# Last routed layer: f16 pairs of the weights, a token table, results stored to their rows

## The diff under test

The matrices of the last routed layer are split into f16 pairs while the layer before runs: for each of its experts the change loads one expert's f32 matrices, takes their largest values, scales and splits them and stores the pairs in DRAM. The expansion pairs (8 MB) and the output biases are loaded to SBUF at the start of the last attention; the reduction pairs (1 MB for an expert) are loaded for each tile through a ring of three buffers. A table in DRAM holds a row for each token: the normalised row, the residual row (stored in the attention's projection stage) and the token's weight. The routing now computes, for each place in the sorted list, the token that stands there; places without a token repeat one of the expert's tokens. Each tile gathers its rows of the table (ring of seven buffers), and its results, already weighted and added to the residual, are scattered to the rows of the output. The combining stage is gone, and so are one of two DRAM lists of sorted rows and its zeroing.

```diff
+            if routed is not None:
+                routed.store_rows(sp, env, added)
...
+    def load_expansion(self, sp):
+        sp.dma_start(self.w1[:], self.dram[0].rearrange("e p n -> p e n")).then_inc(self.w1_loaded, 16)
+        sp.dma_start(self.b2[:], self.w("b2").partition_broadcast(P)).then_inc(self.b2_loaded, 16)
+
+    def store_rows(self, sp, env, added):
+        by_tile = self.rows.rearrange("(t p) r -> p t r", p=P)
+        for g in range(TILES // 4):
+            sp.wait_ge(added, 4 * (g + 1))
+            sp.dma_start(by_tile[:, 4 * g:4 * g + 4, D:2 * D], env.x[:, 4 * g:4 * g + 4, :]).then_inc(self.x_stored, 16)
...
+    def load(self, pool, e):
+        if e:
+            pool.wait_ge(self.split_done, 2 * e)
+        pool.dma_start(self.raw[0][:].rearrange("p (c f) -> p c f", c=DC), self.w("w1")[e].rearrange("(c p) f -> p c f", p=P)).then_inc(self.loaded, 16)
+        pool.dma_start(self.raw[1][:].rearrange("p (c d) -> p c d", c=FC), self.w("w2")[e].rearrange("(c p) d -> p c d", p=P)).then_inc(self.loaded, 16)
+
+    def reduce_tops(self, pool, e):
+        pool.wait_ge(self.topped, 3 * e + 3)
+        if e:
+            pool.wait_ge(self.sized, PairWeights.SIZES * e)
+        self.nc.gpsimd.partition_all_reduce(self.amax[:], self.top[:], P, RMAX).then_inc(self.reduced, 1)
+
+    def store(self, pool, e):
+        for k in range(2):
+            pool.wait_ge(self.split_done, 2 * e + k + 1)
+            pool.dma_start(self.dram[k][e], self.pair[k][:].rearrange("p a n -> p (a n)")).then_inc(self.stored, 16)
+
+    def largest(self, dve, e, k):
+        nc = self.nc
+        if k == 0:
+            dve.wait_ge(self.loaded, 32 * e + 32)
+        if k < 2:
+            nc.vector.tensor_reduce(self.top[:, k:k + 1], self.raw[k][:], AX_X, ALU.max, apply_absolute_value=True).then_inc(self.topped, 1)
+        else:
+            nc.vector.tensor_reduce(self.top[:, 2:3], self.b1[:, bass.ds(e, 1), :].rearrange("p a c -> p (a c)"), AX_X, ALU.max,
+                                    apply_absolute_value=True).then_inc(self.topped, 1)
...
+    def halve(self, act, e, k):
+        if k == 0:
+            act.wait_ge(self.sized, PairWeights.SIZES * e + PairWeights.SIZES)
+            act.wait_ge(self.pair_free, e + 1)
+        self.nc.scalar.activation(self.pair[k][:, 0, :], self.raw[k][:], ACT.Identity, scale=self.down[:, k:k + 1]).then_inc(self.halved, 1)
+
+    def split(self, dve, e, k):
+        dve.wait_ge(self.halved, 2 * e + (k + 1))
+        self.nc.vector.scalar_tensor_tensor(self.pair[k][:, 1, :], self.raw[k][:], self.down[:, k:k + 1], self.pair[k][:, 0, :],
+                                            ALU.mult, ALU.subtract).then_inc(self.split_done, 1)
+
+
+ROW = 2 * D + 1
+XS_RING, W2_RING = 7, 3
...
+def gather_rows(nc, pool, r, j):
+    k = j % XS_RING
+    nc.gpsimd.indirect_dma_start(r["xs"][:, k, :], None, r["rows"],
+                                 bass.IndirectOffsetOnAxis(ap=r["ids"][:, j:j + 1], axis=0)).then_inc(r["xs_loaded"][k], 16)
+
+
+def load_reduction(nc, sp, pairs, r, j):
+    k = j % W2_RING
+    e = sp.value_load(r["expert_of"][0:1, j:j + 1], min_val=0, max_val=E - 1)
+    sp.dma_start(r["w2"][:, k, :], pairs.dram[1][bass.ds(e, 1)].rearrange("a p n -> p (a n)")).then_inc(r["w2_loaded"][k], 16)
...
+        sp.dma_start(gate[:], w("gate_w").rearrange("(c p) e -> p c e", p=P)).then_inc(gate_loaded, 16)
+        for g in range(TILES // 4):
+            sp.wait_ge(normed, 4 * (g + 1))
+            sp.dma_start(by_tile[:, 4 * g:4 * g + 4, 0:D], xn[:, 4 * g:4 * g + 4, :]).then_inc(rows_stored, 16)
+        sp.wait_ge(weighted, 1)
+        sp.dma_start(by_tile[:, :, 2 * D:2 * D + 1], weight[:].unsqueeze(2), allow_slow_non_contiguous=True).then_inc(w_stored, 16)
+        sp.wait_ge(expert_ready, 1)
+        for j in range(W2_RING):
+            load_reduction(nc, sp, pairs, r, j)
...
+        pool.wait_ge(pairs.x_stored, 16 * (TILES // 4))
+        pool.wait_ge(rows_stored, 16 * (TILES // 4))
+        pool.wait_ge(w_stored, 16)
+        pool.wait_ge(ids_ready, 1)
+        for j in range(XS_RING):
+            gather_rows(nc, pool, r, j)
...
+        tt(final[:], place[:], tot_ps[:, 0:E].unsqueeze(1).to_broadcast([P, TILES, E]), ALU.is_equal)
+        tt(final[:], final[:], hot[:], ALU.mult)
+        tt(final[:], final[:], over_e(token), ALU.mult)
+        nc.vector.tensor_reduce(last_token[:], final[:].rearrange("p t e -> p e t"), AX_X, ALU.max).then_inc(final_ready, 1)
...
+        nc.vector.tensor_copy(r["expert_of"][:], tile_expert[:]).then_inc(expert_ready, 1)
...
+        step(nc.vector.tensor_copy(found[:], inv_ps[:, 0:NT]))
+        step(nc.vector.scalar_tensor_tensor(found[:], inv_ps[:, NT:2 * NT], float(P), found[:], ALU.mult, ALU.add))
+        ts(empty[:], found[:], 0.5, None, ALU.is_lt)
+        tt(empty[:], empty[:], fill[:], ALU.mult)
+        nc.vector.scalar_tensor_tensor(r["ids"][:], empty[:], -1.0, found[:], ALU.add, ALU.add).then_inc(ids_ready, 1)
+
+        for table, out in ((pairs.h_scale, r["h_in"]), (pairs.h_down, r["h_down"]), (pairs.y_scale, r["y_back"])):
+            tt(product[:], mine[:], table[:].unsqueeze(1).to_broadcast([P, NT, E]), ALU.mult)
+            reduce(out[:], product[:], ALU.add)
...
+    @block.sync
+    def _(sp):
+        for j in range(W2_RING, NT):
+            sp.wait_ge(y_done, j - W2_RING + 1)
+            load_reduction(nc, sp, pairs, r, j)
+
+    @block.gpsimd
+    def _(pool):
+        for j in range(NT):
+            if j:
+                pool.wait_ge(ys_stored[(j - 1) % 2], 16 * ((j + 1) // 2))
+            pool.wait_ge(y_evac, j + 1)
+            nc.gpsimd.indirect_dma_start(out, bass.IndirectOffsetOnAxis(ap=r["ids"][:, j:j + 1], axis=0),
+                                         ys[:, j % 2, :], None).then_inc(ys_stored[j % 2], 16)
+            if j + XS_RING < NT:
+                gather_rows(nc, pool, r, j + XS_RING)
+        pool.wait_ge(ys_stored[0], 16 * ((NT + 1) // 2))
+        pool.wait_ge(ys_stored[1], 16 * (NT // 2))
+
+    @block.tensor
+    def _(pe):
+        def turn(j):
+            u, k = j % 2, j % XS_RING
+            pe.wait_ge(r["xs_loaded"][k], 16 * (j // XS_RING + 1))
+            if j >= 2:
+                pe.wait_ge(x_high, j - 1)
+                pe.wait_ge(x_low, j - 1)
+            for c in range(DC):
+                last = nc.tensor.transpose(x_ps[:, u, c * P:(c + 1) * P], r["xs"][:, k, c * P:(c + 1) * P], env.ident[:])
+            last.then_inc(x_turned, 1)
+
+        def expand(j):
+            u = j % 2
+            pe.wait_ge(w_copied, j + 1)
+            pe.wait_ge(x_high, j + 1)
+            pe.wait_ge(x_low, j + 1)
+            if j >= 2:
+                pe.wait_ge(h_made, HALVES * (j - 1))
+            for f in range(FC):
+                for c in range(DC):
+                    for m, (a, b) in enumerate(PAIRS_OF_HALVES):
+                        last = nc.tensor.matmul(h_ps[:, u, f * P:(f + 1) * P], w1[:, u, a, c, f * P:(f + 1) * P], x16[:, u, b, c, :],
+                                                start=c == 0 and m == 0, stop=c == DC - 1 and m == 2)
+                if f % FH == FH - 1:
+                    last.then_inc(h_done, 1)
+
+        def reduce(j):
+            u, k = j % 2, j % W2_RING
+            pe.wait_ge(r["w2_loaded"][k], 16 * (j // W2_RING + 1))
+            if j >= 2:
+                pe.wait_ge(y_evac, j - 1)
+            for f in range(FC):
+                if f % FH == 0:
+                    pe.wait_ge(h_low, HALVES * j + f // FH + 1)
+                for m, (a, b) in enumerate(PAIRS_OF_HALVES):
+                    last = nc.tensor.matmul(y_ps[:, u, 0:D], hT[:, u, a, f, :], w2[:, k, b, f, :],
+                                            start=f == 0 and m == 0, stop=f == FC - 1 and m == 2)
+            last.then_inc(y_done, 1)
+
+        turn(0)
+        turn(1)
+        expand(0)
+        for j in range(NT):
+            if j + 2 < NT:
+                turn(j + 2)
+            if j + 1 < NT:
+                expand(j + 1)
+            reduce(j)
+
+    @block.scalar
+    def _(act):
+        def keep_x(j):
+            u = j % 2
+            act.wait_ge(x_turned, j + 1)
+            if j >= 2:
+                act.wait_ge(h_done, HALVES * (j - 1))
+            nc.scalar.activation(x16[:, u, 0], turned(u), ACT.Identity, scale=XN_SCALE).then_inc(x_high, 1)
+
+        def keep_h(j):
+            u = j % 2
+            e = act.value_load(r["expert_of"][0:1, j:j + 1], min_val=0, max_val=E - 1)
+            if j >= 2:
+                act.wait_ge(y_done, j - 1)
+                act.wait_ge(h_low, HALVES * (j - 1))
+            for s in range(HALVES):
+                act.wait_ge(h_done, HALVES * j + s + 1)
+                for f in range(FC)[part(s)]:
+                    made = nc.scalar.activation(h32[:, u, f, :], h_ps[:, u, f * P:(f + 1) * P], func,
+                                                bias=pairs.b1[:, bass.ds(e, 1), f], scale=r["h_in"][:, j:j + 1])
```

(194 more changed lines are left out.)

190 lines of the change are left out of this document (188 added, 2 removed).

## What the kernel has to compute

```python
# x: (2, 1024, 256); four layers, each x + attention(layernorm(x)), then x + ffn(layernorm(x)); the last one:
x = x + _L3_xattn_ref(_layernorm(x, axis=-1), ctx_1024, ctx_1024, mask_Bx1xSxS2_ik1, fside_Bx16xSxS2_0, ...)
x = x + _L3_ffn_ref(_layernorm(x, axis=-1), L3_ffn_gate_w, L3_ffn_w1, L3_ffn_b1, L3_ffn_w2, L3_ffn_b2)

def _L3_ffn_ref(x, gate_w, w1, b1, w2, b2):        # w1: (8, 256, 1024), w2: (8, 1024, 256)
    x_flat = x.reshape(-1, D)                      # 2048 tokens of 256
    router_probs = jax.nn.softmax(x_flat @ gate_w, axis=-1)
    expert_idx = jnp.argmax(router_probs, axis=-1)
    expert_w = jnp.take_along_axis(router_probs, expert_idx[:, None], axis=1)[:, 0]
    out = jnp.zeros_like(x_flat)
    for e in range(NUM_EXPERTS):
        h = jax.nn.gelu(x_flat @ w1[e] + b1[e], approximate=False)
        y = h @ w2[e] + b2[e]
        sel = expert_idx == e
        out = out + jnp.where(sel, expert_w, 0.0)[:, None] * y
    return out.reshape(Bb, Ss, D)
```

## Where the time went without the edit

| what | us |
|---|---|
| median of 3 runs | 3391.13 (3390.62 to 3391.66) |
| the profiled execution's own time | 3388.76 |
| its span | 3387.2 |
| PE busy in the span | 2920.6 (86%) |
| DVE busy in the span | 2081.2 (61%) |
| ACT busy in the span | 1898.3 (56%) |
| POOL busy in the span | 1309.0 (39%) |

### One profiled run, no edit

How to read it: one execution, slowest core, us unless ns; L and a number is a source line. 1 busy time by engine, 2 the same in 40 slices (tenths; PEclk the granted TensorE clock), 3 DMA queues, 4 the chain that set the end, 5 groups by cost and what they waited for, 6 DMA issues and landing times. The chain is left out here.

```text
span 3387.2 us, 67815 instructions
## 1 busy us (share of the span) xinstructions
PE 2920.6 (86%) x26424; PEld 2022.7 (60%) x26425; DVE 2081.2 (61%) x3113; ACT 1898.3 (56%) x2879; POOL 1309.0 (39%) x944
## 2 busy tenths in 40 slices
PE   6769998746979998979998597979999999998596
PEld 3246665424536666446667596766666666667595
DVE  6968887577968883968873223855444444466222
ACT  3448886283658884658884012855555555466131
POOL 2249998020248884148883213810000000055212
PEclk8979998877979999989998798979999999998698
DMA  4611111200022220022222412011000000052512
GB/s 140 230 57 55 54 56 59 91 13 13 1 56 54 57 48 15 1 60 54 54 48 105 153 37 52 2 51 30 26 26 26 26 26 1 1 117 68 213 36 70
DMA packets 218051, 193.17 MB, mean 57 GB/s; under 512 B 126837, under 2 KB 176866, under 8 KB 216738
## 3 DMA queue, kind: packets, MB, share of 16 engines
q1 hardware_dynamic: 210247, 172.30, 17.6%
q0 software_dynamic: 5280, 14.42, 1.3%
q10 hardware_dynamic: 2233, 2.39, 0.2%
HBM read 112.72 MB, written 39.00 MB: 45 GB/s over the span
## 5 line engine op out<-in xcount | busy, mean ns | idle before, releaser
L2667 POOL TENSOR_TENSOR lta_p_lo<-lta_p,lta_p_hi 128x1024 f16<-128x1024 f32 x256 | 538.7, 2131 | 214.7 <-DVE lta_p_hi L2790 214.7
L2862 ACT ACTIVATE lta_p<-lta_banks,lw_gmax 128x512 f32<-128x512 f32 x512 | 323.7, 682 | 110.2 <-PE lta_banks L2705 106.8
L2773 DVE TENSOR_REDUCE lta_s_ps<-lta_s_ps 128x1 f32<-128x1101 f32 x240 | 314.0, 1308 | 102.2 <-PE lta_s_ps L2683 102.2
L3964 PE MATMUL m_y_ps<-m_w,m_hT 128*128 128x256 f16 x3072 | 357.4, 273 | 2.3 <-DVE m_hT L4122 2.3
L3952 PE MATMUL m_h_ps<-m_x,m_w 128*128 128x512 f16 x1536 | 353.2, 380 | 3.7 <-issue 3.7
L4122 DVE TENSOR_TENSOR m_hT<-m_h,m_hT 128x512 f16<-128x512 f32 x256 | 176.8, 692 | 278.8 <-ACT m_hT L4049 277.1
L4049 ACT ACTIVATE m_h<-m_h_ps,m_h_bias,m_h_scale 128x512 f32<-128x512 f32 x256 | 199.3, 778 | 263.7 <-PE m_h_ps L3952 255.5
L3964 PEld LDWEIGHTS m_y_ps<-m_w,m_hT 128*128 128x128 f16 x3072 | 299.9, 98 | 66.1 <-issue 8.1
L1242 POOL TENSOR_TENSOR c0a_tri_p_lo<-c0a_tri_p,c0a_tri_p_hi 128x1024 f16<-128x1024 f32 (+2 forms) x192 | 285.6, 1525 | 58.5 <-DVE c0a_tri_p_hi L1416 57.6
L3952 PEld LDWEIGHTS m_h_ps<-m_x,m_w 128*128 128x128 f16 x1536 | 150.4, 98 | 160.2 <-issue 6.2
L1491 ACT ACTIVATE c0a_tri_p<-c0a_banks,c_size 128x512 f32<-128x512 f32 (+3 forms) x384 | 208.2, 576 | 45.6 <-PE c0a_banks L1310 33.1
(11 more groups left out here) (768 smaller groups left out, 6522.0 us busy)
## 6 DMA issues: line engine op xcount, KB each, us to landing
m_w<-in_L_ffn_w_dram SPq DMA_DIRECT2D x4, 8192.0 KB, 39.0
m_raw<-in_L_ffn_W_dram SPq DMA_DIRECT2D x16, 1024.0 KB, 6.6
lta_q<-ltb_qT SPq DMA_DIRECT2D x96, 128.0 KB, 2.4
c_side<-in_fside_Bx16xSxS_dram SPq DMA_DIRECT2D x16, 616.0 KB, 4.7
c0a_tri_q<-c_near SPq DMA_DIRECT2D x96, 96.0 KB
c0a_tri_k<-c_mixed SPq DMA_DIRECT2D x93, 96.0 KB
lta_k<-ltb_kT SPq DMA_DIRECT2D x64, 137.6 KB, 2.5
lt_vh<-ltb_v SPq DMA_DIRECT2D x64, 128.0 KB
```

The lines of the kernel that those rows point to most:

```text
L2667: nc.gpsimd.tensor_tensor(p_lo[:, slot, :], p32[:, p32_slot(h, j), :], p_hi[:, slot, :], ALU.subtract).then_inc(rested, 1)
L2773: nc.vector.tensor_reduce(ntop_of(h)[:, n:n + 1], scores(h, n), AX_X, ALU.max, negate=True).then_inc(top_ready, 1)
L2862: nc.scalar.activation(p32[0:rows, slot, c * 512:(c + 1) * 512], t_ps[0:rows, c, :], ACT.Exp, bias=bias, scale=p["gmax"][0:rows, 0:1]).the ...
L3964: last = nc.tensor.matmul(y_ps[:, q, 0:D], hT[:, k % 2, a, f, q * P:(q + 1) * P], w2[:, v, b, f, :], start=f == 0 and m == 0, stop=f == FC ...
```

## Expected

The prediction took the last layer as bound stage after stage: routing and scatter, TensorE-bound experts, then gathers and sums. Savings of 32, 26 and 7 us less 7 given back made 58 us, hence 3333 us, range 3314 to 3358.

## Timing with the edit

Faster: a run takes 1.7% less time than it did.

The changed kernel takes 3334.83 us (median of 4 runs, 3332.68 to 3337.32) against 3391.02 us (3390.62 to 3391.66) for the kernel before, run beside it: a ratio of 0.9834, 95% interval 0.9817 to 0.9851, 56.2 us less. The profiled execution took 3337.32 us, with a span of 3335.7 us.

What follows compares the result with a forecast made beforehand.

Steps and rivals of the forecast that it cites:

- 58 us forecast over the changed stretches: Whole change: 65 us saved in the last layer's loop, end and front, less 7 us given back in stages before.
- the 32 forecast: Last layer's expert loop: f16 pairs bring a tile from 7.25 to 6.0 us, 138 us with filling, 32 us saved.
- 7 us of cost in the stages before: Given back: 4 us for added vector work in the layer before, 3 us for 9 MB loaded in the attention.
- the 26 forecast: End of the last layer: shrinks to one combine, scatter and landing, about 7 us, 26 us saved.
- the 7: Front of the last layer: seven gathers replace sixteen scatters and their landing, first expansion near 3177, not 3184: 7 us saved.
- The rival priced at 72 us: Layer before: added VectorE operations delay hidden halves 9 us per expert, 72 us, kernel about 3398 us; chance of slower 0.04.

## Looking back

### Why the forecast of the time held and one step of it failed

The forecast said 3333 us and the median is 3334.83. The steps behind it missed by more than their sum shows: 58 us forecast over the changed stretches, 58.3 us found. The loop gave 8.8 us more than the 32 forecast, and 7 us of cost in the stages before did not come; the end gave 3.5 us less than the 26 forecast, and routing 12.0 less than the 7. That these cancelled so closely is luck.

**The cause of the gain: the expert loop and the end.** The loop went from 170.5 to 129.7 us and the time from the last reduction to the end from 32.8 to 10.3 us. With a fourth product of halves added, and nothing else, the loop took 169.1 us: the f32 loop's time is the time of four products, and the f16 pairs gain by streaming three. With the last block that gathers the results put back, and the rest of the change kept, the end took 34.8 us. Together that is 63.3 us; routing took 5.0 of it back.

**The loop was forecast too long by 8 us.** The step put a tile's products and transposes at 5.7 us, bound by TensorE, and took 6.0 for 23 tiles, 138 us. A tile takes 5.51 us, and starting the loop adds about 3 us once: 129.7 us. TensorE is busy 129.04 us of it, with ScalarE at 105.94 and VectorE at 86.49, so no waits for them needed an allowance. The mechanism was right and the size of the term was not.

The Trainium skill, "FP8 and Floating Point Precision", section "TensorE Precision Notes", says that a true f32 product goes through the array in four passes, high and low halves of each operand against each other. The runs agree: four products of f16 halves gave an expansion of 3.74 us, where the f32 matrices gave 3.73.

**The end was forecast too short by 3 us** (7 us; it is 10.3 us). The last tile's chain is on the timeline of the kernel after:

```profile
3325.56 0.48 DVE L3758 SCALAR_TENSOR_TENSOR m3e_z<-m3e_y_ps,m_y_back,pwh_b 128x256 f32<-128x256 f32 x1 [1.69 <-PE m3e_y_ps L3685]
3326.15 0.48 DVE L3763 SCALAR_TENSOR_TENSOR m3e_ys<-m3e_z,m_xs 128x256 f32<-128x256 f32 x1
3327.41 0.97 POOL L3642 DMA_INDIRECT out_dram<-m3e_ys,m_ids  x1 [2.45 <-DMA out_dram<-m3e_ys,m_ids]
```

The two VectorE steps are done at 3326.63, the scatter is issued until 3328.38, and 7.3 us more pass until the span ends. The 7 us were meant for the combine, the scatter and its landing together; what follows the scatter's issue takes that long alone.

**The failed step: routing.** The forecast let it get 7 us shorter, the first expansion at 3177 in place of 3184, since seven gathers replace sixteen scatters and their landing. It got 5.0 us longer in the first profile, and 3.7 and 5.7 in two more of the unedited change, against the one profile of before; with the same routing but an edited loop or end it took 61.3 and 61.8 us on a further chip, as long as before (61.7). The step counted instructions on GpSimd and VectorE, left out a wait in a DMA queue, and counted a landing as saved that was not.

The queue: the table takes 4 MB of row stores, a place where the kernel before had only loads, and the 8 KB gate matrix now follows the first half of them. The first gate product waited 9.4 us for it; in the kernel before the same load stood first and landed 1.7 us after its issue, and no wait for it shows. The slots were there 38.3 us into the stretch, 30.3 in the kernel before, so about 8 us had been lost by then. The row numbers then followed the slots by 9.0 us, as forecast.

The Trainium skill, "DMA: Bandwidth & Descriptors", section "Queues, rings and completion order", says that SyncE owns one row of rings, one on each DMA engine, and that each engine consumes descriptors in ring order. The trace agrees: the gate load, issued at 3129.07 behind four 512 KB stores, landed at 3142.56, 0.2 us after the last of them, and the product that waited for it started at 3142.70.

The landing: the forecast's times leave about 15 us from the row numbers to the first expansion, and 19.4 us passed. The slots' last step and the row numbers, the last gather and the first instruction of the expert block in the kernel after, then the slots' last step, the last scatter and that first instruction in the kernel before:

```profile
3167.38 0.29 DVE L3531 TENSOR_REDUCE m3r_slot<-m3r_cand 128x16 f32<-128x128 f32 x1
...
3176.36 0.18 DVE L3603 SCALAR_TENSOR_TENSOR m_ids<-m3r_empty,m3r_found 128x23 uint32<-128x23 f32 x1
...
3185.20 0.95 POOL L3394 DMA_INDIRECT m_xs<-pw_rows,m_ids  x1 [0.30 <-issue]
3193.15 1.28 ACT L3724 ACT_TABLE_LOAD   x1 [31.50 <-PEq L66]
```

```profile
3152.52 0.29 DVE L3112 TENSOR_REDUCE m3r_col<-m3r_cand 128x16 f32<-128x128 f32 x1
...
3172.53 0.96 POOL L3051 DMA_INDIRECT sorted_x<-m3r_xn,slot  x1 [0.30 <-issue]
...
3180.36 1.28 ACT L3235 ACT_TABLE_LOAD   x1 [29.31 <-PEq L66]
```

From the end of the last gather's issue (3186.15) to the next block it takes 7.0 us; from the end of the last scatter's (3173.49) it took 6.9. The gathers are fewer, but the wait behind the last one stayed. The last gather landed at 3191.9, 6.7 us after its issue, and the block starts 1.3 us later, as it does in all seven traces with seven gathers. With two gathers in place of seven the experts started about 4.5 us earlier. So the traces suggest that the change of blocks waits for the gathers to land; no run changed their landing alone.

Loading the gate matrix early, beside the unedited change on one chip, took the gate wait of 8.8 us away and gave back only 2.3 us of the stretch, since the first gather was then issued 9.9 us after the row numbers, behind the store of the tokens' weights. On a chip where the row stores landed after 14 to 15 us in place of 21, the same edit gave 4.8 to 5.3 us against the two kernels with an edited loop or end. So where the stores land late, the landing of the table in DRAM sets the start of the experts once the gate matrix is early, not the row numbers.

**What was given back: nothing, where 7 us were charged.** The preparation of eight experts, 73.9 us of large VectorE operations and 32.1 us of ScalarE, left its layer's stretch at 887.15 us (887.44 before); the 9 MB loaded in the attention left that at 132.59 (132.52 before). The rival priced at 72 us, that the added VectorE operations hold up the halves of that layer's hidden values, for which TensorE would wait, did not happen: the operations were spread one to a quarter step, and each of them, 2.0 to 2.3 us, finds room in a quarter step, which takes TensorE 5.2 us (2902.97 to 2908.18 on its timeline after).

### What to carry to other kernels

Where a loop in f32 is bound by TensorE, splitting both operands into f16 halves and summing three of four products takes a quarter off the streamed columns, if the split of the weights has a stage to hide in; look for one that TensorE bounds and whose vector engines idle nearly half the time. Scattering results straight to their rows removed a whole last block here, 24.5 us, and the loop paid 0.9 us for it. Before moving stores ahead of a stage, list what that stage loads through the same queue: here a few KB behind megabytes waited for all of them. Moving the small load gained the whole wait where the stores landed early, and little where they landed late, as the next reader of the table waited in its place. And when work is taken away ahead of a landing, ask whether what replaces it must land as well.

### What was not expected of the hardware

The same program's row stores (512 KB each, in pieces of 1 KB) landed after 14.7 us (median of four) in one set of runs and 21.5 us in another, on another chip; the routing stretch followed, 56.5 and 63.1 us. Which of the two, chip or placement in memory, makes the difference was not tried. The 8 KB store of the tokens' weights, in 2,048 pieces of 4 bytes, took 10.9 us to land although the row stores before it had all landed when it was issued. And the 2,080 us ahead of the changed stretches vary by almost 7 us from one execution to another, as much as the smaller terms of the forecast.
